# Softmax maxima gathered on GpSimd and moved by two transfers, context normalised off VectorE, and the first batch finished in the tail

**Profiler page.** The page is one execution under the profiler, slowest core; times in us unless marked ns, Lnnn a source line. Parts: engine busy times, 40 slices in busy tenths (PEclk is TensorE's granted clock), DMA queues, the critical chain, the costliest instruction groups (busy, mean ns, idle before and its releaser), DMA issues.

```text
span 1187.9 us, 17076 instructions
## 1 busy us (share of the span) xinstructions
PE 1054.0 (89%) x6429; PEld 601.9 (51%) x6429; DVE 783.8 (66%) x1448; ACT 492.1 (41%) x722; POOL 206.3 (17%) x251
## 2 busy tenths in 40 slices
PE   8788958999989878996899998997989997999998
PEld 4233433444434448993344444444778785344445
DVE  5979778888788232555588886824545555688616
ACT  2642430667667501110157674772212211067452
POOL 4556410111110020004111111101300402011000
PEclk9989976899999958998779999999989999689799
DMA  6779701013310516961512231101443440100001
GB/s 209 242 250 332 250 26 61 21 40 121 110 39 12 160 49 227 361 240 51 173 37 47 61 100 29 35 2 36 134 150 106 129 141 2 31 11 12 1 28 35
DMA packets 79571, 121.79 MB, mean 103 GB/s; under 512 B 10125, under 2 KB 53296, under 8 KB 79482
## 3 DMA queue, kind: packets, MB, share of 16 engines
q1 hardware_dynamic: 59782, 79.41, 21.8%
q10 hardware_dynamic: 18932, 39.10, 9.3%
q0 software_dynamic: 768, 2.10, 0.6%
HBM read 92.45 MB, written 27.81 MB: 101 GB/s over the span
## 4 chain that ended last, share of the span: by engine, by line
PE 60%; DVE 26%; DMA 4%; issue 4%; ACT 3%; POOL 2%; ACTq 0%; SPq 0%; DVEq 0%; POOLq 0%
DVE arena L2116 13%; PE bank L1451 11%; PE bank L1411 11%; PE bank L1635 11%; PE st_bank L1563 3%; PE bank L1575 3%; PE st_bank L1436 3%; DMA kparts<-arena 2%; PE bank L1218 2%; PE st_bank L1635 2%; PE st_bank L1368 2%; DVE xn L1746 2%; PE bank L1481 2%; PE bank L1417 1%; DVE bnst L1726 1%
## 5 line engine op out<-in xcount | busy, mean ns | idle before, releaser
L2116 DVE TENSOR_REDUCE arena<-bank 128x1 f32<-128x512 f32 x640 | 400.2, 683 | 66.4 <-PE bank L1411 66.3
L1098 ACT ACTIVATE arena<-st_bank 128x1024 f32<-128x1024 f32 x320 | 316.1, 1022 | 159.9 <-PE st_bank L1436 158.5
L1411 PE MATMUL bank<-g_a 64*128 64x512 f32 x480 | 185.2, 519 | 12.3 <-DVE arena L2116 2.9
L1451 PE MATMUL bank<-arena,vaug 128*9 128x256 f32 (+2 forms) x2560 | 175.1, 392 | 1.7 <-ACT arena L1098 1.7
L1411 PEld LDWEIGHTS bank<-g_a 64*128 64x128 f32 x480 | 75.9, 200 | 122.1 <-DVE arena L2116 83.6
L1635 PE MATMUL bank<-g_a,g_w 128*128 128x512 f32 x512 | 120.3, 396 | 4.3 <-DVE g_w L2320 3.2
L1436 PE MATMUL st_bank<-g_a 64*128 64x512 f32 x480 | 116.9, 443 | 0.0
L1635 PEld LDWEIGHTS bank<-g_a,g_w 128*128 128x128 f32 x512 | 97.7, 192 | 26.1 <-DVE g_w L2320 3.6
L1451 PEld LDWEIGHTS bank<-arena,vaug 128*9 128x9 f32 (+2 forms) x2560 | 56.6, 93 | 80.5 <-issue 42.7
L1411 PE MATMUL bank<-g_x,g_a 64*128 64x512 f32 x160 | 64.2, 531 | 9.5 <-DVE arena L2116 4.3
L1436 PEld LDWEIGHTS st_bank<-g_a 64*128 64x128 f32 x480 | 61.3, 191 | 6.6 <-issue 0.5
(11 more groups left out here) (301 smaller groups left out, 1400.3 us busy)
## 6 DMA issues: line engine op xcount, KB each, us to landing
arena<-in_glu_w SPq DMA_DIRECT2D x39, 512.0 KB, 3.4
arena<-kv_table SPq DMA_DIRECT2D x11, 1024.0 KB, 8.1
ctxT<-in_glu_w ACTq DMA_DIRECT2D x22, 512.0 KB, 6.6
arena<-in_w SPq DMA_DIRECT2D x20, 512.0 KB, 6.0
kparts<-arena ACTq DMA_DIRECT2D x12, 512.0 KB, 5.6
arena<-in_w ACTq DMA_DIRECT2D x12, 512.0 KB, 3.5
xnT<-kv_table SPq DMA_DIRECT2D x5, 1024.0 KB, 7.6
g_a<-kparts SPq DMA_DIRECT2D x24, 192.0 KB
```

The costliest lines, as they stand in the source:

```text
L1098: act.activation(prob[sl % PROBS], st_bank[sl % 2][:], ACT.Exp, scale=scale).then_inc(exp_ready, 1)
L1411: pe.matmul(bank[TURN_BANKS[place % 3]], Qc[gi % KQ_BUFS][rows, hh, qt * P:(qt + 1) * P], Kc[gi % KQ_BUFS][rows, half * CH:(half + 1) * CH ...
L1451: ins = pe.matmul(bank[7][at:at + dh + 1, 0:D], vaug[l][:, b * KT + 2 * m + i, h0 + hh, :], tiles[:, a], start=(m == 0 and i == 0), stop=( ...
L2116: dve.tensor_reduce(mxh[gi % 2][:, col, hf:hf + 1], bank[TURN_BANKS[place % 3]], AX.X, ALU.max).then_inc(max_red, 1)
```

**Timings so far.**

- median of 3 runs: 1185.84 us (1185.82 to 1187.46)
- profiled execution: 1189.92 us, span in the profile 1187.9 us
- TensorE, matmuls: 1054.0 us busy, 89%
- VectorE: 783.8 us busy, 66%
- ScalarE: 492.1 us busy, 41%
- GpSimd: 206.3 us busy, 17%
- mean granted clock of TensorE: 0.913

**Task.**

```python
# layers 1 to 3; H, dh = (16, 8), (16, 16), (8, 4)
q = (layernorm(x) @ Wq + bq).reshape(B, 512, H, dh)
k = (ctx @ Wk + bk).reshape(B, 1024, H, dh)
v = (ctx @ Wv + bv).reshape(B, 1024, H, dh)
A = softmax(scale * einsum('blhe,bshe->bhls', q, k), axis=-1)
x = x + tanh(g_xattn[l]) * (einsum('bhls,bshd->blhd', A, v).reshape(B, 512, H * dh) @ Wo + bo)
x = x + tanh(g_ffn[l]) * ffn_l(layernorm(x))   # int8 product, top-1 experts, gated unit, time mix
```

**Patch.**

- The first matmul for maxima runs ahead of the first score by 28 steps in place of 30.
- The keys' constant rows hold -1 in place of 1, so that maxima are sent unnegated. Both heads' queries share one tile (different row halves).
- VectorE itself transposes a group's maxima in 32x32 blocks; GpSimd gathers the blocks by four copies of 8x32, splits them as before, and two transfers (one for each part) carry both heads. TensorE's transpose and ScalarE's copy for this are gone, and their turn in the three rotating banks with them.
- The context (all but the last of each attention) is copied out of its bank by ScalarE and normalised by GpSimd (power -1, then a product).
- The first batch's projection, addition and layer statistics start 14 slots before the end of the score slots; VectorE evacuates its transposed context in place of ScalarE. Where one of these steps stands, no holding matmuls are put.
- Between leading maxima 14 and 28, after every second one, eight small bf16 matmuls (64x256, alternating between the row halves) are added (`warm`).

```diff
--- before.py
+++ after.py
@@ -45,6 +45,7 @@
 SHIFT_ROWS = 2
+SQ = 32
 KQ_BUFS = 4
@@ -68,6 +69,11 @@
+def contexts_read(l, g):
+
+    return (GROUP0[l] + g) // 2 + 1 - (l - 1)
+
+
 def chunk_rows(k):
@@ -83,12 +89,10 @@
 HALVES = HG * QT * 2
-LEAD = HALVES + 14
+LEAD = HALVES + 12
 VALUES_LAG = 3
-
-TURN_LAG = 3
-NORMAL_AFTER = 2
 TAIL_HOLDS = 2
+WARM_FROM, LEAD_HOLDS = 14, 4
 TURN_BANKS = (4, 5, 6)
...
@@ -132,13 +136,13 @@
     for b in range(B - 1):
-        first = (b + 1) * batch * KT + CTX_SLOT + 3
+        first = NGROUPS[l] * KT - LEAD // HG + 1
+        assert first > (b + 1) * batch * KT + CTX_SLOT
         for i, step in enumerate([("heads", (b, c)) for c in range(EC[l])] + [("out", (b, i)) for i in range(2)]):
-            finish[first + FINISH_EVERY * i] = step
-        last = first + FINISH_EVERY * (EC[l] + 2)
+            finish[first + i] = step
+        last = first + EC[l] + 2
         finish[last] = ("variance", b)
         finish[last + NORMAL_LAG] = ("normalise", b)
-    later = []
@@ -152,26 +156,20 @@
                 steps.append((("late tokens", "late query", "late split")[(TOKENS_AT_MAX, QUERY_AT_MAX, SPLIT_AT_MAX).index(u)],))
-            if later and later[0][0] <= u:
-                steps.append(later.pop(0)[1])
-            if u > HALVES and u % HALVES == TURN_LAG:
-                turn("turn", u // HALVES - 1)
-            if u == total:
-                turn("turn", NGROUPS[l] - 1)
+            if u % HALVES == 0:
+                steps.append(("shift", u // HALVES - 1))
+            if WARM_FROM <= u <= LEAD and u % HG == 0:
+                steps.append(("warm",))
         turn("context", g)
-        later.append((u + NORMAL_AFTER, ("normal", *steps[-1][1:])))
-
-    def normal_now():
-        while later:
-            steps.append(later.pop(0)[1])
+        steps.append(("normal", *steps[-1][1:]))
             maxima(LEAD + HG * sl - sl % 2)
-            if u == total and LEAD + HG * (sl - 1) >= total:
+            if u == total and LEAD + HG * (sl - 1) >= total and sl not in finish:
                 for _ in range(TAIL_HOLDS):
@@ -181,19 +179,13 @@
             if kt == CTX_SLOT and g and g % 2 == 0:
-                if u == total:
-                    normal_now()
                 context(g - 1)
-                if u == total:
-                    normal_now()
             if sl in finish and finish[sl][0] in ("heads", "out"):
-                normal_now()
                 turn(*finish[sl])
     context(NGROUPS[l] - 1)
-    normal_now()
     steps.append(("tokens", 0))
...
@@ -451,15 +443,17 @@
         Kc = [g_x[0][:, 0, :]] + [g_a[0][0][:, 2 * i:2 * i + 2, :].rearrange("p a b -> p (a b)") for i in range(KQ_BUFS - 1)]
-        Qc = [g_a[0][0][:, 2 * (KQ_BUFS - 1):, :]] + [g_a[0][1][:, HG * i:HG * (i + 1), :] for i in range(KQ_BUFS - 1)]
+        Qc = [g_a[0][0][:, 2 * (KQ_BUFS - 1), :]] + [g_a[0][1][:, HG * i, :] for i in range(KQ_BUFS - 1)]
         r = Region(NF * CH + (KQ_BUFS - 1) * HG * CH)
         mxh = [r.take([HG * QT, 2]) for _ in range(2)]
-        mxg = [r.take([HG * QT]) for _ in range(2)]
-        shn = [r.take([P]) for _ in range(2)]
+        mxg = [r.take([SQ]) for _ in range(2)]
+        mxt = [r.take([SQ]) for _ in range(2)]
+        mxq = r.take([P])
         shp = [[r.take([P], F32R) for _ in range(SHIFT_ROWS)] for _ in range(2)]
+        ctx_sums = [r.take([QT * 2 * HG * (max(dh for _, dh, _ in ATT.values()) + 1)]) for _ in range(2)]
         pvs = [xnT[:, 1, CH + i * D:CH + (i + 1) * D] for i in range(2)]
-        rsum = r.take([QT, 2 * HG])
+        rsum, rsum_p = r.take([QT, 2 * HG]), r.take([QT, 2 * HG])
         qph = [[r.take([CH], F32R) for _ in range(PARTS)] for _ in range(2)]
@@ -516,6 +510,11 @@
+        def context_sums(l, n):
+
+            dh = ATT[l][1]
+            return ctx_sums[n % 2][:, 0:QT * 2 * HG * (dh + 1)].rearrange("p (q h e) -> p q h e", q=QT, h=2 * HG)
+
         def out0(t):
...
@@ -693,16 +692,14 @@
                 sp.wait_ge(qp_st[k % 2], 16 * PARTS * (k // 2 + 1))
-                load_rows(l, g, [Qc[gi % KQ_BUFS][:, i] for i in range(HG)], qparts[l], slice(b * S, (b + 1) * S))
+                load_rows(l, g, Qc[gi % KQ_BUFS], qparts[l], slice(b * S, (b + 1) * S))
                 sp.wait_ge(max_lo, gi + 1)
-                for h in range(HG):
-                    for i in range(SHIFT_ROWS):
-                        row = h * HALF_P + i
-                        sp.dma_start(Qc[gi % KQ_BUFS][row:row + 1, h].bitcast(F32).rearrange("o (q n) -> o q n", n=P),
-                                     shp[gi % 2][i][h * QT:(h + 1) * QT, :].bitcast(F32)).then_inc(shift_ld[gi % KQ_BUFS], 16)
+                for i in range(SHIFT_ROWS):
+                    sp.dma_start(Qc[gi % KQ_BUFS][i:i + HALF_P + 1:HALF_P].bitcast(F32).rearrange("h (q n) -> h q n", q=QT),
+                                 shp[gi % 2][i][0:HG * QT].bitcast(F32)).then_inc(shift_ld[gi % KQ_BUFS], 16)
...
@@ -832,40 +830,59 @@
-            def shift_rows(l, g):
+            def shift_rows(l, g, shifts, contexts):
                 gi = GROUP0[l] + g
+                pool.wait_ge(max_lo, shifts)
+                if contexts:
+                    pool.wait_ge(norm_ready, contexts)
                 pool.wait_ge(st_mm, KT * (gi - KQ_BUFS + 1))
                 for h in range(HG):
-                    ins = pool.memset(Qc[gi % KQ_BUFS][h * HALF_P:h * HALF_P + SHIFT_ROWS, h].bitcast(F32), 0.0)
+                    ins = pool.memset(Qc[gi % KQ_BUFS][h * HALF_P:h * HALF_P + SHIFT_ROWS].bitcast(F32), 0.0)
                 ins.then_inc(kq_clear, 1)
-            def keys_ones(l, g):
-                return pool.memset(Kc[(GROUP0[l] + g) % KQ_BUFS].bitcast(F32), 1.0)
+            def keys_minus_ones(l, g):
+                return pool.memset(Kc[(GROUP0[l] + g) % KQ_BUFS].bitcast(F32), -1.0)
             def attention(l):
+                shifts, contexts = GROUP0[l], 0
                         if g:
-                            keys_ones(l, g)
+                            keys_minus_ones(l, g)
                         pool.memset(Qc[(GROUP0[l] + g) % KQ_BUFS].bitcast(F32), 0.0).then_inc(kq_clear, 1)
                 for step in schedule(l):
-                    if step[0] == "turn":
+                    if step[0] == "shift":
                         gi = GROUP0[l] + step[1]
-                        pool.wait_ge(max_neg, gi + 1)
-                        ch.link(pool.tensor_copy(shp[gi % 2][0][0:HG * QT, :], shn[gi % 2][0:HG * QT, :]))
-                        pool.tensor_tensor(shp[gi % 2][1][0:HG * QT, :], shn[gi % 2][0:HG * QT, :], shp[gi % 2][0][0:HG * QT, :].bitcast(F32),
-                                           ALU.subtract).then_inc(max_lo, 1)
-                        if KQ_BUFS <= step[1] + 3 < NGROUPS[l]:
-                            shift_rows(l, step[1] + 3)
+                        pool.wait_ge(max_tr, gi + 1)
+                        if gi >= 2:
+                            pool.wait_ge(shift_ld[(gi - 2) % KQ_BUFS], 16 * SHIFT_ROWS * ((gi - 2) // KQ_BUFS + 1))
+                        for r in range(P // SQ):
+                            ch.link(pool.tensor_copy(mxq[0:HG * QT, r * SQ:(r + 1) * SQ], mxt[gi % 2][r * SQ:r * SQ + HG * QT, :]))
+                        ch.link(pool.tensor_copy(shp[gi % 2][0][0:HG * QT], mxq[0:HG * QT]))
+                        shifts = gi + 1
+                        pool.tensor_tensor(shp[gi % 2][1][0:HG * QT], mxq[0:HG * QT], shp[gi % 2][0][0:HG * QT].bitcast(F32), ALU.subtract).then_inc(max_lo, 1)
+                    elif step[0] == "score" and step[2] == CLEAR_SLOT and KQ_BUFS <= step[1] + 3 < NGROUPS[l]:
+                        shift_rows(l, step[1] + 3, shifts, contexts)
+                    elif step[0] == "normal" and step[1] < NGROUPS[l] - 1:
+                        _, g, _ = step
+                        n, dh = (GROUP0[l] + g) // 2, ATT[l][1]
+                        b, h0 = g // (ATT[l][0] // HG), (g % (ATT[l][0] // HG) - 1) * HG
+                        pool.wait_ge(ctx_read, contexts_read(l, g))
+                        dst = xn[:, b * QT:(b + 1) * QT, h0 * dh:(h0 + 2 * HG) * dh].rearrange("p q (h e) -> p q h e", h=2 * HG)
+                        sums = context_sums(l, n)
+                        contexts = n + 1
+                        ch.link(pool.tensor_tensor(rsum_p, sums[:, :, :, dh], bc(minus_one[:, 0:1].unsqueeze(2), [P, QT, 2 * HG]), ALU.pow))
+                        pool.tensor_tensor(dst, sums[:, :, :, 0:dh], bc(rsum_p.unsqueeze(3), [P, QT, 2 * HG, dh]), ALU.mult).then_inc(norm_ready, 1)
                     elif step[0] == "variance":
                         inverse_deviation(2 * l + 1, [step[1]])
+                        pool.wait_ge(rstd_ready, B * (2 * l + 1) + step[1] + 1)
             pool.wait_ge(prepv_mm, NCT)
-            keys_ones(1, 0).then_inc(kq_clear, 1)
+            keys_minus_ones(1, 0).then_inc(kq_clear, 1)
             inverse_deviation(1)
...
@@ -1082,13 +1099,14 @@
```

(86 more changed lines are left out.)

**Estimate beforehand.** TensorE and VectorE, both nearly full, feeding each other through three PSUM banks were taken as the bound. Savings of 18 + 12 + 3 + 3 = 36 us, taken as 32 us, gave 1154 us, range 1136 to 1173 us.

**After the run.** Faster: a run takes 4.7% less time than it did.

The changed kernel takes 1133.93 us, the median of 4 runs (1131.02 to 1135.56), against 1186.65 us for the kernel before, run beside it. The ratio is 0.953, 95% interval 0.947 to 0.959: 4 to 5% faster, and just under the low end of the predicted range. The profiled execution took 1135.49 us (span 1133.8 us).

What follows compares the result with a forecast made beforehand.

Steps and rivals of the forecast that it cites:

- one deduction: On the whole sum: 32 us taken of 36 us, since TensorE's own work, nearly full, may become the limit.
- the first step: In each attention's steady beat: removing the maxima's transpose and bank turn, with the normalising, saves some 18 us over 40 groups.
- Half of the 44.9 us of waits at TensorE's transpose: At the maxima's transpose on TensorE: waits of 30.9 and 14.0 us, half counted as real idle time.
- Moving the finish: First batch's finish leaves each attention's middle: 19 us saved over three attentions, some 7 us given back in the tails.
- The 6.5 us for an attention: Finish cost per attention: two groups and a finish pass, 304.08 to 334.15 us, against about 23.5 us for two undisturbed groups.
- Two fewer leading maxima: In each attention's tail: one slot shorter, about 1 us each, 3 us in all.
- the small matmuls among the leading maxima: In each lead, where TensorE runs thinly and first products are slow: may save 1 us per attention, 3 us.
- The context's bank held by ScalarE, and the late shift: Bank waits behind ScalarE's exponentials, shift late for first scores: 1 us per group, about 1188 us; slower by over 0.2%: 0.06.

**Why the time fell by more than was predicted.**

The direction was right, but three sizes were too small, one deduction was made that the outcome did not call for, and most of the waits that the first step was read from do not hang on the transpose's engine. The prediction was 32 us less, 1154 us; the kernel takes 1133.93 us, some 53 us less (ratio 0.953). Putting parts back one upon another splits it. The main cause is that the transpose of the maxima (their turn in the rotating banks) and the normalising of the context left TensorE's and VectorE's beat: with both put back on their old engines the kernel took 1162.48 us, ratio 0.976, so they are worth 0.020 to 0.022, 24 to 26 us (0.020 if the ratio of the two medians, 0.956, is taken for the change). The finish of the first batch (its projection, addition and statistics, moved from the middle of each attention to its end) is worth some 15 us more (1175.83 us, ratio 0.988, with it back in the middle as well), and the rest 14 us. "Middle" is here the part of an attention from its first exponential to its last reduction, "tail" what follows.

- *Taking the transpose of the maxima and its bank turn away, with the normalising, saves 18 us.* This step failed in size: the ends of the attentions were put at nothing. For the middles it was close, which grew by 15.4 us with both put back. There they cost more together than the 4.5 and 3.8 us that they cost singly. At a granted clock of 1.00 in the first attention two groups took 22.34 us in the changed kernel, 22.6 us with the turn back, 22.76 us with the normalising back, 23.35 us with both and 23.67 us in the kernel before. Both take turns in the same three rotating banks; the six normalisings of the first middle kept TensorE's matmuls waiting for 3.9 us with the turn beside them, 2.1 us without it.
- *The same step, at the ends.* Another 12 us lie in the tails. The last transpose must wait for the last reductions while no maxima are left to fill TensorE: with the turn alone put back (1149.95 us) TensorE stood 1.58 us there in each attention, 4.7 us in sum, and the three tails grew by 13.9 us. At a clock of 1.00, in the first, a tail grew by 2.0 us. In the third the granted clock was 0.78 and then 0.50 in the finish behind the stop, value products took 1.82 us in place of 0.98 us, and the tail took 25.9 us against 17.8 us. But without the small matmuls that tail also fell to 0.50, with TensorE never idle, and took 22.3 us. So what the clock adds to these tails is real in the traces, and its cause stays open.
- *Half of the 44.9 us of waits at TensorE's transpose (weight load and matmul both counted) is idle time that goes with the transpose.* The waits are gone, but moving the transpose was not needed for most of that. Before, TensorE's matmuls stopped for 14.0 us at 30 transposes in the middles. With turn, normalising and finish all put back and 28 leading maxima kept, they stopped at none of them; by the order of steps the value products then come between the transpose and the maximum whose bank it takes, which no run tried alone. Two groups took 0.34 us less than before, some 6 us over the 17 pairs of groups in the middles, an estimate from these numbers. This was counted with the turn and belongs to the rest.
- *Moving the finish saves 19 us in the middles and gives 7 us back in the tails, 12 us net.* The net was nearly right, 15 us, but by two misses that cancel, which is luck: with the finish in the middle the middles were 24.5 us longer and the tails 9.5 us shorter (26.7 and 14.5 us when turn and normalising were back too). The 6.5 us for an attention had been taken from two marks of the chain. The rows of VectorE hold more: in the second attention 4.9 us of its own work and 8.6 us of waiting for the projection's product.
- *Two fewer leading maxima save 3 us and the small matmuls among the leading maxima 3 us.* Too small together: 14 us (0.0117) are left when turn, normalising and finish are all put back. The tails, where the 3 us were expected, are only 1.4 us shorter there; the rest of the gain lies before them. Some 6 us are the beat without its stops, named above. The starts of the first and second middle, at a granted clock of 1.00 and not 0.50 to 0.75, are worth 2.4 and 2.1 us, the third nothing. Without the small matmuls alone the kernel took 1136.7 us, 3 us more, which the intervals do not separate. Neither 30 leading maxima, nor the single query tile, nor the two transfers in place of four was tried alone, so how the remainder divides is not shown.
- *4 us were taken off the sum because TensorE's own work might become the limit.* The outcome did not call for this deduction, but the reason for it was sound: in the changed kernel's first middle TensorE is busy for 154.37 of 158.1 us and none of its matmuls waits, while VectorE is busy for 145.65 us and waits 11.2 us for maxima.
- *The context's bank held by ScalarE, and the late shift,* the strongest way to a longer time, did not come: in the first and second middle the trace shows no wait of a matmul for ScalarE or for a transfer. (1 us for each of 40 groups on 1154 us would also have been 1194 us, not 1188 us.)

The clock is a part of this, not the whole. The granted clock in the middles was 0.96, 0.97 and 0.87 before and 1.00, 1.00 and 0.95 after; 1.00 is the higher of its two levels (2.4 GHz) and 0.50 the lower (1.2 GHz). The Trainium skill, in "TensorE: Matmul & The Clock Gate", Part 1, says that the default state is throttled and that activity releases the throttle. The traces agree: in the kernel before the clock is 0.57 to 0.58 in the leads, with 39 matmuls in the 21.8 us of the first, and 1.00 once scores, values and maxima fill the engine.

**What to carry to other kernels.**

Where two engines pass a few banks round and both are nearly full, price what two small steps in that rotation do together: here they lengthened two groups by 0.3 and 0.4 us singly and by 1.0 us together. Price such a step at the end of the loop as well as in its beat, since there nothing fills the wait (here 1.58 us each time, and 2 us of tail at full clock). When a wait vanishes with a change, see whether it comes back when the step is put back; here it stayed away with the transpose back on TensorE, in an order of steps shifted by two maxima. Work moved into a tail is not free: count what it adds there (here 10 to 15 us for 25 us saved).

**What the runs showed of the hardware.**

- Power -1 on GpSimd took 2900 ns for 128x16, and 1037 ns for a power on 128x4; the product for 128x256 that follows took 622 ns. No instruction waits for the power on 128x16 or for the product here, though the power alone is 49.3 us over the kernel.
- A transpose of 128x32 f32 in 32x32 blocks took VectorE 211 ns, and each gather of 8x32 by GpSimd 201 ns; TensorE's transpose of 128x8 took 269 ns. The Trainium skill, in "VectorE: DVE Perf Modes", section "The three transpose paths", says that VectorE transposes 32x32 blocks only and leaves them in SBUF, while TensorE's goes to PSUM. That agrees with what the four gathers are for, and with the bank that the change sets free.
- A granted clock of 0.50 does not need a stop of TensorE. In the third tail of the kernel without the small matmuls TensorE was busy all the time, with 28 matmul records in 5 us, and the clock was 0.60 and then 0.50. A stop of 1.58 us with the same finish behind it went with 0.50 over 7 us in one attention and left 1.00 in another, so a single trace does not give its price.
